# Casting DMA for the modulation weights, staged DVE casts for the attention weights

## The edit

The modulation weights are now loaded block by block by GpSimd's casting DMA straight into `mring`, 24 DMAs, of which block j waits for the matmuls of block j-2. The V, K and Q weights are now loaded by SyncE as float32 pieces of 128 x 256, 16 for a stage, into two staging buffers in `sm2`, and DVE casts each into its slot. As `sm2` is used by the layer norm, the first load waits for its end (`w_h`).

```diff
--- before.py
+++ after.py
@@ -373,32 +373,22 @@
     w_smat = sVE.n
 
     mod_mm_base = sMM.n
-    mod_cast = {}
+    for j in range(24):
+        st("gpsimd", lambda e, j=j: e.dma_start(
+            out=mring[:, (j % 2) * NKC * 512:((j % 2) + 1) * NKC * 512], in_=wmod_d[j]),
+           waits=[(sMM, mod_mm_base + j - 1)] if j >= 2 else [],
+           inc=(sM0 if j % 2 == 0 else sM1), inck=16)
     w_modtt = 0
     for j in range(24):
+        wld = 16 * (j // 2 + 1)
+        sMp = sM0 if j % 2 == 0 else sM1
         slot = mring[:, (j % 2) * NKC * 512:((j % 2) + 1) * NKC * 512]
-        for kc in range(NKC):
-            sST = sST0 if kc % 2 == 0 else sST1
-            stg = mstg[:, (kc % 2) * 512:(kc % 2 + 1) * 512]
-            st("sync", lambda e, j=j, kc=kc, stg=stg: e.dma_start(
-                out=stg, in_=wmod_d[j][:, kc, :]),
-               waits=[(sVE, mod_cast.get((j, kc - 2),
-                                         mod_cast.get((j - 1, NKC - 2 + kc), 0)))],
-               inc=sST, inck=16)
-            wst = sST.n
-            mod_cast[(j, kc)] = st("vector", lambda e, j=j, kc=kc, stg=stg:
-                                   e.tensor_copy(
-                out=mring[:, (j % 2) * NKC * 512 + kc * 512:
-                          (j % 2) * NKC * 512 + (kc + 1) * 512], in_=stg),
-                waits=[(sST, wst)] +
-                      ([(sMM, mod_mm_base + j - 1)] if (kc == 0 and j >= 2) else []))
         for kc in range(NKC):
             st("tensor", lambda e, kc=kc, slot=slot: e.matmul(
                 psE[:, :], smat[:, kc * 128:(kc + 1) * 128],
                 slot[:, kc * 512:(kc + 1) * 512],
                 start=(kc == 0), stop=(kc == NKC - 1)),
-               waits=([(sVE, mod_cast[(j, kc)])] if True else []) +
-                     (([(sVE, w_smat)] +
+               waits=(([(sMp, wld), (sVE, w_smat)] +
                        ([(sVE, w_modtt)] if j >= 1 else []))
                       if kc == 0 else []),
                inc=(sMM if kc == NKC - 1 else None))
@@ -619,24 +609,34 @@
     ev_ld = {}
     ev_done = {}
 
+    stg_state = {"ci": 0, "cast": {}}
+
     def emit_ev_load(ev):
         i = ev_index[ev]
         sl = slot_of[ev]
-        sA = sAs[sl]
-        wcred = [(sMM, ev_done[events[i - 2]])] if i >= 2 else []
-        if i == 1:
-            wcred = wcred + [(sSE, w_cos)]
+        wcred = ([(sMM, ev_done[events[i - 2]])] if i >= 2 else
+                 [(sSE, w_h)])
         if ev[0] == "V":
-            g = ev[1]
-            st("gpsimd", lambda e, sl=sl, g=g: e.dma_start(
-                out=slots[sl][:, 0:4096], in_=wv_d[g]), waits=wcred, inc=sA, inck=16)
+            srcs = [(wv_d[ev[1]][:, c, :], c * 256) for c in range(16)]
         else:
             h = ev[1]
-            st("gpsimd", lambda e, sl=sl, h=h: e.dma_start(
-                out=slots[sl][:, 0:2048], in_=wk_d[h]), waits=wcred, inc=sA, inck=16)
-            st("gpsimd", lambda e, sl=sl, h=h: e.dma_start(
-                out=slots[sl][:, 2048:4096], in_=wq_d[h]), inc=sA, inck=16)
-        ev_ld[ev] = sA.n
+            srcs = ([(wk_d[h][:, 2 * c:2 * c + 2, :], c * 256) for c in range(8)] +
+                    [(wq_d[h][:, 2 * c:2 * c + 2, :], 2048 + c * 256) for c in range(8)])
+        for n, (sap, doff) in enumerate(srcs):
+            ci = stg_state["ci"]; stg_state["ci"] = ci + 1
+            sST = sST0 if ci % 2 == 0 else sST1
+            stg = sm2[:, 512 + (ci % 2) * 256: 512 + (ci % 2 + 1) * 256]
+            st("sync", lambda e, sap=sap, stg=stg: e.dma_start(out=stg, in_=sap),
+               waits=(wcred if n == 0 else []) +
+                     [(sVE, stg_state["cast"].get(ci - 2, 0))],
+               inc=sST, inck=16)
+            wst = sST.n
+            stg_state["cast"][ci] = st("vector", lambda e, sl=sl, doff=doff, stg=stg:
+                                       e.tensor_copy(
+                out=slots[sl][:, doff:doff + 256], in_=stg),
+                waits=[(sST, wst)] +
+                      ([(sSE, w_cos)] if (i == 1 and n == 0) else []))
+        ev_ld[ev] = stg_state["cast"][stg_state["ci"] - 1]
 
     emit_ev_load(events[0])
     emit_ev_load(events[1])
@@ -665,7 +665,7 @@
                         psE[:, 0:256], h_sb[:, kc * T + kkc * 128: kc * T + kkc * 128 + 128],
                         slots[sl][:, kc * 256:(kc + 1) * 256],
                         start=(kc == 0), stop=(kc == NKC - 1)),
-                       waits=(([(sAs[sl_v], ev_ld[v_ev]), (sSE, w_ln1_last_sq)]
+                       waits=(([(sVE, ev_ld[v_ev]), (sSE, w_ln1_last_sq)]
                                if kkc == 0 else []) +
                               ([(sVE, w_vgrp_evac[g])] if (kc == 0 and kkc > 0) else
                                [(sVE, w_vgrp_evac[g - 1] if g > 0 else 0)]
@@ -692,7 +692,7 @@
                     pst, slots[sl][:, kc * 128:(kc + 1) * 128],
                     h_sb[:, kc * T + tkc * 512: kc * T + (tkc + 1) * 512],
                     start=(kc == 0), stop=(kc == NKC - 1)),
-                   waits=([(sAs[sl_kq], ev_ld[kq_ev])] +
+                   waits=([(sVE, ev_ld[kq_ev])] +
                           ([(sSE, hrope.get((h, tkc - 1), 0))] if tkc > 0 else
                            [(sSE, hrope.get((h - 1, "q1"), 0))]))
                    if kc == 0 else [],
@@ -847,7 +847,8 @@
             in_=bnc_d[48 + h:49 + h, 0:1024].broadcast_to((128, 1024))),
            waits=[(sLR, w_lrw)] + ([(sVE, w_ynorm)] if h >= 2 else
                                     [(sVE, scale_state["fold"][-1]
-                                      if scale_state["fold"] else 0)]),
+                                      if scale_state["fold"] else 0),
+                                     (sVE, ev_ld[events[-1]])]),
            inc=sRB, inck=16)
         wrb = sRB.n
         w_ynorm = st("vector", lambda e, h=h, rb=rb: e.tensor_tensor(
```

## The computation

```python
mod = (silu(c) @ wmod).reshape(4, 6, 1, 2048)      # c [4,2048], wmod [2048,12288]
sa, ca, ga, sb, cb, gb = mod's six parts           # ga, gb kept at least 0.25 from zero
h = layernorm(x) * (1 + ca) + sa                   # x [4,2048,2048]
q, k, v = h @ wq.T, h @ wk.T, h @ wv.T             # 16 heads of 128, weights 2048x2048 f32
q, k = rope(q), rope(k)                            # on the first 64 of the 128
y = softmax(q @ k.T / sqrt(128)) @ v
x = x + ga * (y @ wo.T)
h = layernorm(x) * (1 + cb) + sb
# bitlinear: activations quantised to 8 bits by row, weights to -1, 0, 1 by mean(|w|)
x = x + gb * bitlinear(silu(bitlinear(h, w1)) * bitlinear(h, w2), w3)   # d_ff 8192
```

## The kernel as it stood

| what | value |
| --- | --- |
| time, median of 2 runs | 8556.38 us (8554.73 to 8558.04) |
| the profiled execution's own time | 8495.29 us |
| its span, slowest core | 8493.7 us |
| busy PE / DVE / ACT | 39% / 35% / 36% of the span |
| DMA engines | hardware queue 24.8%, casting (software) queue 2.9% |
| modulation stage | 85 to 760 us |
| layer norm | 760 to 990 us |
| attention with the V and KQ stages | 990 to about 3160 us |

### Profiler output for the unedited kernel

One profiled execution on the slowest core, in us unless ns is written; L12 is line 12 of the kernel. 1 busy time (PEld: TensorE's weight loads), 2 busy tenths in 40 slices (PEclk: granted clock), 3 DMA queues, 4 the chain that ended last, 5 costly groups with the idle time before them and its releaser, 6 DMA issues.

```text
span 8493.7 us, 57242 instructions; the slowest of 8 cores (8481.2 to 8493.7 us)
## 1 busy us (share of the span) xinstructions
PE 3336.0 (39%) x12300; PEld 1305.3 (15%) x12512; DVE 2932.9 (35%) x4193; ACT 3055.9 (36%) x4011; POOL 39.0 (0%) x76
## 2 busy tenths in 40 slices
PE   1333344545454535400656655661111111155544
PEld 0000112222122211100222222220000000011111
DVE  4223412111121211367333333335666666511111
ACT  0001253434434341246333333333555555422222
POOL 0000000000000000000000000000000000000000
PEclk9998677877787867655778888885555555576777
DMA  6553043333434333210222222220111011133333
GB/s 140 152 150 90 19 129 112 92 98 101 126 81 123 93 116 92 79 38 0 89 81 87 89 89 79 89 89 24 34 34 34 30 33 34 55 103 105 104 109 105
DMA packets 442897, 706.66 MB, mean 83 GB/s; under 512 B 50307, under 2 KB 197766, under 8 KB 441472
## 3 DMA queue, kind: packets, MB, share of 16 engines
q1 hardware_dynamic: 432192, 661.04, 24.8%
q0 software_dynamic: 10368, 41.95, 2.9%
HBM read 693.97 MB, written 50.51 MB: 88 GB/s over the span
## 4 chain that ended last, share of the span: by engine, by line
DVE 24%; DMA 24%; ACT 24%; PE 12%; issue 9%; SPq 5%; DVEq 1%; ACTq 1%
DMA wfl<-w 12%; DVE sm L256 6%; DMA mstg<-wmod 6%; ACT tmpb L250 6%; DMA rbc<-w 4%; PE ps L1395 4%; ACT esb L805 4%; PE ps L664 3%; PE ps L901 2%; DVE ternB L1166 2%; ACT sgntmp L1159 1%; ACT terntmp L1152 1%; ACT sgntmp L1161 1%; ACT sgntmp L1156 1%; ACT terntmp L1364 1%
## 5 line engine op out<-in xcount | busy, mean ns | idle before, releaser
L1395 PE MATMUL ps<-q3c,ternA 128*128 128x512 bf16 x2007 | 762.1, 554 | 1928.6 <-DVE ternA L1372 1922.9
L250 ACT ACTIVATE tmpb<-sm,consts 128x512 f32<-128x512 f32 x1120 | 808.5, 722 | 171.9 <-DVE sm L256 118.1
L256 DVE SCALAR_TENSOR_TENSOR sm<-tmpb,sm 128x512 f32<-128x512 f32 x1120 | 774.8, 692 | 206.8 <-ACT tmpb L250 134.1
L1183 PE MATMUL ps<-q,ternA 128*128 128x512 bf16 x2007 | 563.3, 446 | 362.6 <-DVE ternB L1166 358.6
L1395 PEld LDWEIGHTS ps<-q3c,ternA 128*128 128x128 bf16 x2048 | 254.7, 130 | 2435.9 <-issue 2389.4
L1364 ACT ACTIVATE terntmp<-wfl,wsc 128x512 f32<-128x512 f32 x256 | 184.7, 721 | 1136.1 <-DMA wfl<-w 1066.8
L1372 DVE TENSOR_TENSOR ternA<-terntmp,sgntmp 128x512 bf16<-128x512 f32 x256 | 177.1, 692 | 1182.2 <-ACT sgntmp L1369 1182.2
L794 PE MATMUL ps<-qsb,ksb 128*128 128x512 bf16 x504 | 205.9, 420 | 927.8 <-ACT esb L805 838.6
L1194 PE MATMUL ps<-q,ternB 128*128 128x512 bf16 x2007 | 449.8, 379 | 2.2
L396 PE MATMUL ps<-mring,smat 128*128 128x512 bf16 x377 | 217.7, 587 | 540.9 <-DVE mring L390 539.6
L1163 DVE TENSOR_TENSOR ternA<-terntmp,sgntmp 128x2048 bf16<-128x2048 f32 x64 | 146.7, 2292 | 792.4 <-ACT sgntmp L1156 718.8
(11 more groups left out here) (200 smaller groups left out, 4605.4 us busy)
## 6 DMA issues: line engine op xcount, KB each, us to landing
wfl<-w SPq DMA_DIRECT2D x1024, 256.0 KB, 4.4
mstg<-wmod SPq DMA_DIRECT2D x384, 256.0 KB, 2.7
rbc<-w SPq DMA_DIRECT2D x256, 256.0 KB, 4.3
wfl<-w SPq DMA_DIRECT2D x512, 128.0 KB, 2.3
q3c<-q3s SPq DMA_DIRECT2D x384, 128.0 KB, 2.2
xst<-x2s SPq DMA_DIRECT2D x32, 512.0 KB, 3.7
hs<-hch SPq DMA_DIRECT2D x128, 128.0 KB, 1.7
hch<-hs SPq DMA_DIRECT2D x128, 128.0 KB, 2.2
```

The costliest lines, as they stand in the source:

```text
L250: sws[j] = st("scalar", lambda e, ch=ch, src_u=src_u: e.activation(out=ch["bb"], in_=src_u, func=AF.Sign, bias=consts[:, 8:9]), waits=[(sV ...
L256: e.scalar_tensor_tensor(out=ch["tb"], in0=ch["bb"], scalar=-(k / 2.0), in1=src_u, op0=ALU.mult, op1=ALU.add),
L1183: e.matmul((psU0 if th == 0 else psU1)[:, 0:512], tA[:, kc * 128:(kc + 1) * 128], q12[:, kc * OWN + th * 512: kc * OWN + (th + 1) * 512], ...
L1395: tsl=tsl: e.matmul(psx[:, 0:512], tsl[:, di * 128:(di + 1) * 128], qsl[:, th * 512:(th + 1) * 512], start=(k3 == 0), stop=(k3 == NFC - 1)),
```

## Forecast, written ahead of the run

The staging ring was taken to pace the modulation stage, and all 24 staged attention loads to be exposed. 46 + 148 + 262 - 335 = +121 us on 8556 us; predicted 8675 us, range 8560 to 8800 us.

## Timing with the edit

Run time went up by 1.9%.

| | before | after |
| --- | --- | --- |
| median, us | 8512.01 (8495.82 to 8558.04, 10 runs) | 8672.57 (8662.37 to 8725.36, 11 runs) |
| ratio to before | 1 | 1.0189 (95% interval 1.0163 to 1.0214) |
| profiled execution, slowest core | 8493.7 | 8710.7 |

The change costs 161 us, 1.9%; the interval takes in 2%, so whether the slowdown passes 2% stays open. With all runs counted, the median of before is 8512 us and not the 8556 us of the first two runs.

The account below looks back on a forecast made before the run.

Parts of the forecast that it names:

- SyncE's list: After 14 KQ stages, staged pieces stand on SP before the weight-scale pieces ACT needs before the exps: 14 x 19 = 262 us.
- the forecast's 23 us for 16 pieces: Staged attention load: 2.3 us landing plus 0.6 us cast and hand-over, 2.9 us a round, 16 pieces on two buffers.
- the forecast's 72 us: KQ end to exps: first scale piece 25 us after KQ, then 1.95 us a piece; 53 us before the change.
- DVE's list: Eight loads follow a V stage; the rope on DVE waits for their casts: 8 x 18 = 148 us.
- The first loads: The first two attention-weight loads wait for the layer norm's end and precede every V evacuation on DVE: 46 us lost.
- The modulation stage: Casting queue replaces the staging ring and loads 100.7 MB at about 300 GB/s in 340 us: 335 us saved.
- The forecast's end near 425 us: Modulation stage: 340 us of weight loading from about 70 us on, so that it ends near 425 us.
- The fear of a slower block: Modulation stage: a 4.2 MB block takes 18 us, not 14, giving about 8775 us; slower by over 2% had chance 0.33.

## Looking back

### Why the prediction was right, and where its terms were off

The prediction was a sum of four terms: 335 us saved in the modulation stage, and 46 + 148 + 262 us lost by the staged loads of the attention weights; +121 us, 8675 us. (The two larger losses are written as 8 x 18 and 14 x 19, which are 144 and 266; the total is the same.) The measured time is 8672.57 us. The sign, the mechanisms and the ranking of the terms were right. That the time was met within 3 us is luck: the forecast stood on 8556 us for the kernel before, which with ten runs is 8512 us, and the difference was put at 121 us where 161 us were measured.

In what follows a V stage is the matmuls of V for two heads, a KQ stage those of K and Q for one head with their rope, and the weight-scale pieces are 24 pieces of w1, w2 and w3 in each head, which SyncE loads and whose absolute values ACT must sum before it starts on the exps. A staged load is the 16 pieces of 128 KB of one stage's weights, each loaded by SyncE and cast by DVE.

**The main cause.** The change puts these 16 pieces, each with a landing and a DVE cast, into the strictly ordered lists of SyncE and DVE, ahead of work that the next stage needs. With only the attention weights staged, the kernel took 9087.65 us, 1.0645 of before; with only the modulation weights changed, 8169.21 us, 0.9589. The loss is larger than the gain, and the whole change is 1.0189.

- **SyncE's list, the largest term.** Predicted: after 14 of the 16 KQ stages ACT waits for weight-scale pieces that SyncE issues only behind 16 staged pieces, 19 us each, 262 us in all. Measured: 24.3 us each, 340 us. With the scale pieces put ahead of the staged ones and nothing else changed, the stretch from KQ to the exps fell from 80.7 to 52.0 us and the time to 0.9846 of before. The wait was right and was sized too small in three steps. The staged load delays the issue of the first scale piece to 24.1 us after KQ, about as the forecast's 23 us for 16 pieces. From its issue this piece takes another 4.9 us to ACT, where the forecast leaves it 2 us: it is two DMAs of 256 KB, which take 4.3 us to land, and it is summed 29.0 us after KQ and not 25. And the 24 pieces then take 51.8 us and not 47: the 1.95 us a piece were read from one head, and in the mean of before it is 2.16 us (45.3 us for 21 pieces). The slower pace holds for the kernel before as well, whose exps begin 56.4 us after KQ and not 53, so that of the 8.7 us by which the forecast's 72 us fell short 3.4 us drop out of the difference.
- **DVE's list.** Predicted: behind each of 8 V stages the rope waits 18 us for the casts, 148 us in all. Measured: 21.7 us each, 174 us. With these casts made by GpSimd, the KQ stage fell from 49.0 to 28.0 us and the time from 1.0189 to 1.0007 of before. The wait itself is 19.6 us of this. What was left out is the clock: after 21 us of idle time PE runs the next 16 matmuls in 5.68 us in the mean and not 3.61, which ACT then waits for. In the head that was looked at they took 6.34 us, and the granted clock of these 8 us is 0.61, mostly the lower of the two levels (1.2 and not 2.4 GHz), between stretches at 1.00.
- **The first loads.** Predicted 46 us, measured 20 + 23 = 43 us. They wait for the layer norm, because their staging buffers lie in a tile that it uses, and they stand ahead of the V evacuations on DVE; no run took the two apart.
- **The modulation stage.** Predicted: 300 GB/s, 14 us a block, 335 us saved. Measured: 333 GB/s, 12.6 us a block, 382 us saved. The rate was taken from the first 85 us of before, 19 MB at a mean DMA share of 0.74. The trace splits this share into 0.68 of the casting queue and 0.06 of the hardware queue; by its own 0.68, some 58 us, the queue moved these 19 MB at an estimated 325 GB/s, near the 333 measured. The forecast's end near 425 us also holds 15 us beyond its 70 + 340 that it does not name; the stage ended at 375.8 us. The Trainium skill, "DMA: Bandwidth & Descriptors", section "Bandwidth", puts the limit for one of two streaming cores of an HBM pair at about 358 GB/s; the 333 GB/s of this trace are 93% of that. By that figure the stage would have been put at an estimated 281 us of pure transfer, nearer to the 290 us of the trace than the forecast's 340.
- **The fear of a slower block.** The prediction's strongest way to a clear slowdown was 18 us a block, as only two loads are in flight. A block does take 18.1 us to land, but the two overlap, and the period is 12.6 us. What a landing takes is not what a block costs.

So the errors cancelled in part: the losses in the attention were put 78 and 26 us too low and 3 us too high, and the gain in the modulation 47 us too low, which leaves the difference 54 us too low. The stretches up to the end of the attention sum to +174 us, where +121 us were forecast.

The same page of the Trainium skill says in its section "Issuing engines are not separate DMA queues" that issuing from several engines only saves the sequencer's own time for the issue, usually small. No run here tests that for the transfers by themselves. But in these traces an issue that waits for a cast holds all issues behind it in its list, and that was worth 24 us a head, while the 16 DMA engines were busy at a mean share of 0.29 (22 us of one such load): the place in the list decided, and not the bandwidth.

### What to carry to other kernels

Before a load is moved from one engine's list to another's, look at what stands behind it there: a staged load here held the issuing list and the casting list for its full length, 23 us for 16 pieces of 128 KB on two buffers, though the casts themselves are 16 x 0.29 = 4.7 us of it. Put such a load behind the issues that the next stage waits for, which moved the time from 1.0189 to 0.9846 of before here, or give the casts to an engine whose list nobody waits for, which for the casts behind the V stages alone moved it to 1.0007. The two together were not tried. The casting DMA did its work at over twice the rate of the two-buffer ring (333 against 150 GB/s of float32), and a kernel with only that half of the change ran at 0.9589 of the time.

### What was not expected of the hardware

- In the modulation stage PE was busy 219 of 675 us before, in single matmuls 1.76 us apart, at a granted clock of 1.00. After, it was busier (140 of 295 us), in bursts of 16 matmuls with 6 to 7 us of pause, at 0.67, and the median matmul took 631 ns and not 586. The stage with the larger busy share had the lower clock. Whether the stage would be shorter at the full clock, as each block's matmuls release its slot, was not tried.
- A cast of 128x256 from float32 to bf16 took 0.29 us on DVE and, in the median, 0.40 us on GpSimd, both in SBUF. But 193 of the 1024 GpSimd casts took over 0.7 us, and during these DVE was busy for 0.72 us in the mean, mostly with the rope's two-input instructions. The rope's copies were slowed too: 0.47 us beside a GpSimd cast and 0.42 us otherwise. With a landing of 2.2 us on two buffers this lengthened the KQ stage by only 0.7 us against before.
- With the scale pieces ahead and no weight load beside them, KQ end to exp took 52.0 us, and 56.4 us in the kernel before, where a casting load of 2 MB starts at the same moment. The whole of it lies before the fourth scale piece, which reaches ACT 6.1 us after KQ in the one and 11.2 us in the other. In the last two heads of the kernel before, only a casting load of 1 MB, of `wo`, stands there, and it is 8.0 us. That the casting load costs the scale pieces beside it these 4 to 5 us fits all three, though no run changed it alone; the change took it away, and the 24.3 us a head are what is left after that.
